# A two-layer conditioned transformer on eight cores: work at the stage boundaries taken by token tile, and the second layer's rotation moved ahead of its norm

**Profile.** One profiled execution on the slowest core, in us unless ns is written; L12 is line 12 of the kernel. 1 busy time (PEld: TensorE's weight loads), 2 busy tenths in 40 slices (PEclk: granted clock), 3 DMA queues, 4 the chain that ended last, 5 costly groups with the idle time before them and its releaser, 6 DMA issues.

```text
span 487.6 us, 6177 instructions; the slowest of 8 cores (483.9 to 487.6 us)
## 1 busy us (share of the span) xinstructions
PE 454.2 (93%) x2286; PEld 301.4 (62%) x2286; DVE 291.3 (60%) x345; ACT 203.3 (42%) x332; POOL 126.4 (26%) x134
## 2 busy tenths in 40 slices
PE   1889999999998999999989997989999989999996
PEld 0667664333475888888847764433336668888874
DVE  2367845769764855553436878768775566614225
ACT  2261135578426632522355234456683564102000
POOL 6430005023232700200145789631622200000000
PEclk9999999999997999999999999689999999999999
DMA  7959922544407093243052043364622334300002
GB/s 223 282 128 247 209 52 77 130 101 120 173 11 250 0 266 123 88 139 121 0 181 90 9 112 68 84 137 162 136 89 87 128 131 143 117 0 0 1 0 86
DMA packets 30759, 54.87 MB, mean 113 GB/s; under 512 B 3637, under 2 KB 4917, under 8 KB 30730
## 3 DMA queue, kind: packets, MB, share of 16 engines
q1 hardware_dynamic: 29722, 54.40, 39.3%
q10 hardware_dynamic: 1008, 0.08, 0.2%
HBM read 40.71 MB, written 1.05 MB: 86 GB/s over the span
## 4 chain that ended last, share of the span: by engine, by line
PE 60%; issue 16%; DVE 7%; POOL 5%; ACT 4%; DMA 3%; POOLq 3%; DVEq 1%; SPq 1%; ACTq 0%
PE psum L616 10%; PE psum L617 9%; PE psum L618 9%; PE psum L759 6%; PE psum L767 5%; PE psum L749 4%; PE psum L731 4%; DMA raw<-in_qk 3%; PE psum L629 3%; PE psum L630 3%; PE psum L631 3%; POOL sinv L1151 2%; DVE row_max L1085 2%; POOLq L1150 2%; ACT probs L937 2%
## 5 line engine op out<-in xcount | busy, mean ns | idle before, releaser
L1085 DVE TENSOR_REDUCE row_max<-psum 128x2 f32<-128x1024 f32 x64 | 75.0, 1215 | 17.9 <-PE psum L731 17.9
L937 ACT ACTIVATE probs<-psum 128x512 f32<-128x512 f32 x128 | 66.1, 604 | 38.5 <-PE psum L749 38.5
L616 PE MATMUL psum<-h_high,w_high 128*128 128x512 f32 (+1 forms) x184 | 74.2, 403 | 4.4 <-DVE h_low L1061 4.4
L617 PE MATMUL psum<-h_low,w_high 128*128 128x512 f32 (+1 forms) x184 | 73.0, 397 | 0.0
L618 PE MATMUL psum<-h_high,w_low 128*128 128x512 f32 (+1 forms) x184 | 72.7, 395 | 0.0
L616 PEld LDWEIGHTS psum<-h_high,w_high 128*128 128x128 f32 (+1 forms) x184 | 34.9, 190 | 15.6 <-issue 5.8
L629 PE MATMUL psum<-stacks,qk 128*128 128x512 f32 (+1 forms) x108 | 42.3, 392 | 0.2 <-DVE stacks L472 0.2
L630 PE MATMUL psum<-stacks,qk 128*128 128x512 f32 (+1 forms) x108 | 42.1, 390 | 0.0
L631 PE MATMUL psum<-stacks,qk 128*128 128x512 f32 (+1 forms) x108 | 42.0, 389 | 0.0
L749 PE MATMUL psum<-stacks 98*128 98x512 f32 x128 | 40.6, 437 | 0.3 <-DVE row_max L1085 0.2
L472 DVE TENSOR_TENSOR w_low<-raw,w_high 128x2048 fp32r<-128x2048 f32 (+2 forms) x16 | 38.1, 2385 | 4.5 <-ACT w_high L460 3.9
(11 more groups left out here) (133 smaller groups left out, 749.7 us busy)
## 6 DMA issues: line engine op xcount, KB each, us to landing
raw<-in_mod SPq DMA_DIRECT2D x12, 1024.0 KB, 5.4
stacks<-qk SPq DMA_DIRECT2D x96, 128.0 KB, 2.6
raw<-in_a SPq DMA_DIRECT2D x6, 1024.0 KB, 6.1
raw<-in_down SPq DMA_DIRECT2D x6, 1024.0 KB, 6.7
raw<-in_qk SPq DMA_DIRECT2D x4, 1024.0 KB, 12.8
raw<-in_v SPq DMA_DIRECT2D x2, 1024.0 KB, 7.4
raw<-in_proj SPq DMA_DIRECT2D x2, 1024.0 KB, 7.9
raw<-in_g SPq DMA_DIRECT2D x2, 1024.0 KB, 5.7
```

The costliest lines, as they stand in the source:

```text
L616: pe.matmul(target, sh, mh, start=(i == 0), stop=False)
L617: pe.matmul(target, sh, ml, start=False, stop=False)
L937: act.activation(probs[:, kt % 2, h, :], bank[b], ACT.Exp, scale=SCALE).then_inc(*exped.post((l, g, kt, h)))
L1085: dve.tensor_reduce(row_max[:, g % 2, heads, qt], psum[:, b:b + 2, :], AX.X, ALU.max).then_inc(*max_read.post((l, g, qt, pair)))
```

**Starting point.**

| | before |
|---|---|
| time, median of 3 runs | 489.26 us |
| the profiled execution's own time, and its span | 489.39 us, 487.6 us |
| PE busy | 454.2 us (93%) |
| DVE busy | 291.3 us (60%) |
| ACT busy | 203.3 us (42%) |
| POOL busy | 126.4 us (26%) |
| span of the eight cores | 483.9 to 487.6 us |
| mean granted TensorE clock of the eight cores | 0.975 to 0.989 |

**Task.**

```python
# layer 0
shift_msa, scale_msa, gate_msa, shift_mlp, scale_mlp, gate_mlp = split(silu(c) @ w_ada + b_ada, 6)
q, k, v = (layernorm(x) * (1 + scale_msa) + shift_msa) @ w_qkv      # 16 heads of 32
x = x + gate_msa * (softmax(q @ k.T / sqrt(32)) @ v @ w_proj + b_proj)
x = x + gate_mlp * (gelu((layernorm(x) * (1 + scale_mlp) + shift_mlp) @ w_fc1 + b_fc1) @ w_fc2 + b_fc2)
# layer 1: rmsnorm in place of layernorm, six vectors from c @ ada_w.T + ada_b
q, k, v = (rmsnorm(x) * (1 + scale) + shift) @ qkv_w.T
q, k = rmsnorm(q, q_norm_w), rmsnorm(k, k_norm_w)                   # within each head of 32
q, k = rotate(q, positions), rotate(k, positions)                   # pairs of features, 15 angles
x = x + gate * (softmax(q @ k.T / sqrt(32)) @ v @ proj_w.T + proj_b)
x = x + gate * ((silu(h @ w1.T) * (h @ w3.T)) @ w2.T)               # h from rmsnorm(x), hidden size 1365
```

**Patch.** In `tail`, steps are ordered tile by tile, the first two tiles of the projection are finished ahead of the last two, and fewer `occupy` steps are left. All adds of `update` are on VectorE. The copies of the conditioning rows are a step of their own (`mod_copy`) with two buffers. In layer 1 the rotation is done before the norm's factor is multiplied in (`norm`); six of the eight norm factors (three pairs) come from a square root on ScalarE and a reciprocal with one correcting step on VectorE, two still from GpSimd's power; all rotation of the second half of the heads is on GpSimd; row maxima and V products take other places. In the attention loop the reciprocal of the softmax sums is taken from 16 columns between two transposes on VectorE, in place of two reciprocals of 256 columns.

```diff
-        rows = [("mod_rows", l, shift, b), ("mod_rows", l, scale, b + 1), ("mod_rows", l, gate_of, b + 1)]
-        outs = [("mod_out", l, shift, b + 2), ("mod_out", l, scale, b), ("mod_out", l, gate_of, b + 3)]
+        rows = [("mod_rows", l, j, b + i) for i, j in enumerate((shift, scale, gate_of))]
+        copies = [("mod_copy", *r[1:]) for r in rows]
+        outs = [("mod_out", l, shift, b + 3), ("mod_out", l, scale, b), ("mod_out", l, gate_of, b + 1)]
         if stage == 1:
 
             s = [product[0], update[0], product[1], stats[0], update[1], product[2], apply[0], stats[1], update[2], turn[0],
-                 product[3], apply[1], stats[2], turn[1], update[3], apply[2], turn[2], rows[0], rows[1], outs[0], stats[3],
-                 ("occupy", 3, b), outs[1], apply[3], ("occupy", 2, b + 1), rows[2], ("occupy", 2, b), turn[3], outs[2],
-                 ("occupy", 5, b + 1)]
+                 product[3], apply[1], stats[2], turn[1], rows[0], rows[1], update[3], stats[3], apply[2], copies[0], turn[2],
+                 outs[0], copies[1], rows[2], outs[1], copies[2], ("occupy", 2, b + 2), apply[3], turn[3], outs[2],
+                 ("occupy", 3, b)]
         else:
-            s = [*product, update[0], update[1], stats[0], update[2], stats[1], rows[0], update[3], apply[0], rows[1],
-                 outs[0], stats[2], ("occupy", 3, b), turn[0], apply[1], outs[1], stats[3],
-                 ("occupy", 6 if stage == 0 else 2, b + 1), turn[1], apply[2], apply[3],
-                 rows[2], turn[2], ("occupy", 1, b), turn[3], outs[2], ("occupy", 4, b + 1)]
+            s = [*product, update[0], stats[0], update[1], stats[1], update[2], apply[0], copies[0], turn[0], rows[0], rows[1],
+                 stats[2], update[3], apply[1], turn[1], outs[0], copies[1], apply[2], stats[3], turn[2], outs[1], rows[2],
+                 copies[2], apply[3], turn[3], outs[2], ("occupy", 3, b + 2)]
...
-            s += Q(0, 0) + Q(0, 1) + [("rms", 0, 0), ("split", ("v", 1, 0), "parts", "dve")] + Q(0, 2)
-            s += [("rms", 0, 1), ("rope", 0, 0), ("rms", 0, 2)] + Q(0, 3) + [("rope", 0, 1), ("rms", 0, 3)] + Q(1, 0) + [("rope", 0, 2)]
-            s += [Q(1, t)[0] for t in range(1, TT)] + [("rope", 0, 3), ("rms", 1, 0), ("square", 1, 1)]
-            s += [("occupy", 14, 4), q(0), k(0), ("stack", l, 0), ("rms", 1, 1), ("square", 1, 2), v(0), maximum(0, 0), v(1), ("rms", 1, 2),
-                  ("square", 1, 3), maximum(0, 1), ("rms", 1, 3), v(2), maximum(0, 2), q(1), k(1), maximum(0, 3),
-                  ("exp_table", l)]
-            s += [v(3), ("rows", l, 0, next(ring)), ("stack", l, 1), maximum(1, 0), ("rope", 1, 1), ("rope", 1, 2),
-                  ("rope", 1, 3), ("occupy", 7, O_BANK), maximum(1, 1)]
+            s += [("split", ("v", 1, 0), "parts", "pool")] + Q(0, 0) + [("rms", 0, 0), ("rope", 0, 0)]
+            s += Q(0, 1) + [("rms", 0, 1), ("rope", 0, 1)] + Q(0, 2) + [("rms", 0, 2), ("rope", 0, 2), ("norm", 0, 0)]
+            s += Q(0, 3) + [("rms", 0, 3), ("root", 0, 1), ("rope", 0, 3), ("norm", 0, 1), ("root_inverse", 0, 1),
+                            ("norm", 0, 2), ("norm", 0, 3)]
+            s += Q(1, 0) + [("rms", 1, 0), ("rope", 1, 0)] + Q(1, 1) + [("rms", 1, 1), ("rope", 1, 1), ("root", 1, 0), v(0)]
+            s += [("occupy", 2, 0), q(0), k(0), ("stack", l, 0)] + Q(1, 2) + [("root_inverse", 1, 0), ("norm", 1, 0), ("norm", 1, 1)]
+            s += [maximum(0, 0), ("rms", 1, 2), ("rope", 1, 2)] + Q(1, 3) + [maximum(0, 1), ("rms", 1, 3), ("rope", 1, 3)]
+            s += [("root", 1, 1), v(1), q(1), k(1), ("stack", l, 1), maximum(0, 2), ("exp_table", l), v(2), maximum(0, 3)]
+            s += [("root_inverse", 1, 1), ("norm", 1, 2), ("norm", 1, 3), ("rows", l, 0, next(ring)), maximum(1, 0)]
+            last_v = v(3)
 
             q, k, v, maximum = products(l, iter([2, 3] * 2))
             pair = lambda g, qt, i: ("max", l, g, qt, i)
-            quads = {(0, 0): [pair(1, 2, 0)], (0, 1): [pair(1, 3, 0)], (0, 2): [("rows", l, 1, 0)],
-                     (0, 3): [maximum(2, 0)], (1, 0): [pair(2, 2, 0)], (1, 1): [pair(2, 3, 0)],
-                     (1, 2): [("rows", l, 2, 0), q(3), k(3)], (1, 3): [pair(3, 0, 1)], (2, 0): [pair(3, 2, 0)], (2, 1): [pair(3, 3, 0)]}
-            pairs = {(0, 0): [pair(1, 2, 1)], (0, 1): [pair(1, 3, 1), ("rope", 1, 0)], (0, 2): [q(2), k(2)],
-                     (0, 3): [maximum(2, 1)], (1, 0): [pair(2, 2, 1)], (1, 1): [pair(2, 3, 1)], (1, 2): [pair(3, 0, 0)],
+            quads = {(0, 0): [pair(1, 1, 0), pair(1, 1, 1), pair(1, 2, 0), last_v],
+                     (0, 1): [pair(1, 2, 1), pair(1, 3, 0), pair(1, 3, 1)], (0, 2): [("rows", l, 1, 0), q(2), k(2)],
+                     (0, 3): [maximum(2, 0), maximum(2, 1)], (1, 0): [pair(2, 2, 0)], (1, 1): [pair(2, 3, 0)],
+                     (1, 2): [("rows", l, 2, 0), q(3), k(3)], (1, 3): [pair(3, 0, 1)], (2, 0): [pair(3, 2, 0)],
+                     (2, 1): [pair(3, 3, 0)]}
+            pairs = {(1, 0): [pair(2, 2, 1)], (1, 1): [pair(2, 3, 1)], (1, 2): [pair(3, 0, 0)],
                      (1, 3): [maximum(3, 1)], (2, 0): [pair(3, 2, 1)], (2, 1): [pair(3, 3, 1)], (2, 2): [("rows", l, 3, 0)]}
...
-                early = 1 if (l, g, kt) == (1, 0, 2) else 3
+                early = 1 if (l, g, kt) == (1, 0, 2) else 4 if (l, g, kt) == (1, 0, 0) else 3
                 s += [("scores", l, g, kt, h) for h in range(GH)] + ahead[:early]
-                if (g, kt) in ((0, 0), (0, 1)):
-                    s += [("occupy", 3, S_BANK)]
+                if (l, g, kt) in ((0, 0, 0), (0, 0, 1), (1, 0, 1)):
+                    s += [("occupy", 3 - l, S_BANK)]
...
-                    s += [[("o_copy", l, g - 1), ("inverse", l, g - 1, 0)], [("inverse", l, g - 1, 1), ("scale", l, g - 1)],
+                    s += [[("o_copy", l, g - 1), ("inverse", l, g - 1)], [("scale", l, g - 1)],
...
-        part, final = ([("proj", l, t, *chunks) for t in range(TT)] for chunks in ((0, DC - 1), (DC - 1, DC)))
-        s += tail(2 * l, part[0:3] + final[0:1] + part[3:4] + final[1:])
+        s += [("inverse", l, NG - 1), ("scale", l, NG - 1), ("o_split", l, NG - 1)]
+
+        s += tail(2 * l, [("proj", l, 0, 0, DC - 1), ("proj", l, 1, 0, DC - 1), ("proj", l, 0, DC - 1, DC),
+                          ("proj", l, 1, DC - 1, DC), ("proj", l, 2, 0, DC), ("proj", l, 3, 0, DC)])
...
-            return "pool" if half and t else "dve"
+            return "pool" if half else "dve"
 
         def rope(engine, half, t, others):
 
             nat = qk_nat[half][:, t, :]
-            heads = nat.rearrange("p (h d) -> p h d", d=HD)
-            engine.tensor_tensor(heads, heads, sinv[:, half * TT + t, :].unsqueeze(2).to_broadcast([P, HEADS, HD]),
-                                 ALU.mult)
-            engine.drain()
             pairs = nat.rearrange("p (s h a e) -> p s h a e", s=2, e=2, a=PAIRS)
-            neighbours = others[:].rearrange("p (s h a e) -> p s h a e", s=2, e=2, a=PAIRS)
+            neighbours = others.rearrange("p (s h a e) -> p s h a e", s=2, e=2, a=PAIRS)
+            engine.wait_ge(*nat_ready.at((half, t)))
             for e in range(2):
                 engine.tensor_tensor(neighbours[:, :, :, :, e], pairs[:, :, :, :, 1 - e],
                                      swap[:, t, :, :, e].unsqueeze(2).to_broadcast([P, 2, HEADS // 2, PAIRS]), ALU.mult)
             wide = nat.rearrange("p (s h d) -> p s h d", s=2, d=HD)
+            engine.wait_ge(*squared.at((half, t)))
             engine.drain()
             engine.tensor_tensor(wide, wide, turn[:, t, :, :, :].rearrange("p s a e -> p s (a e)").unsqueeze(2)
                                  .to_broadcast([P, 2, HEADS // 2, HD]), ALU.mult)
             engine.drain()
-            return engine.tensor_tensor(nat, nat, others[:], ALU.add)
-
-        def adder(s, t):
-
-            return "pool" if s == 0 and t % 2 == 0 else "dve"
+            engine.tensor_tensor(nat, nat, others, ALU.add)
+            engine.drain()
+
+        def normalise(engine, half, t):
+
+            engine.wait_ge(*(inv_by_power.at((half, t)) if (half, t // 2) == (0, 0) else inv_by_root.at((half, t // 2))))
+            heads = qk_nat[half][:, t, :].rearrange("p (h d) -> p h d", d=HD)
+            return engine.tensor_tensor(heads, heads, sinv[:, half * TT + t, :].unsqueeze(2)
+                                        .to_broadcast([P, HEADS, HD]), ALU.mult)
...
+                elif kind == "root":
+                    half, pair = step[1:]
+                    i = half * TT + 2 * pair
+                    act.wait_ge(*sum_ready.at((half, 2 * pair + 1)))
+                    act.activation(root[:, i:i + 2, :], ssum[:, i:i + 2, :], ACT.Sqrt, bias=eps[:]
+                                   ).then_inc(*root_ready.post((half, pair)))
...
-                    if s_copy(g):
-                        act.wait_ge(*summed.at((l, g, TT - 1)))
```

(115 more changed lines are left out.)

24 lines of the change are left out of this document (9 added, 15 removed).

**After the run.** New time over old: 1.0201, so slower.

The changed kernel takes 499.64 us (median of 4 runs, 499.21 to 500.21) against 489.54 us for the kernel before in the same comparison: 1.0201 times as long, with a 95% interval of 1.0182 to 1.0220. It is slower by 10.1 us where 12 us of gain were forecast.

The account below looks back on a forecast made before the run. TensorE was taken to bound the kernel, 454.2 of 487.6 us busy. Gains of 5 + 2.5 + 0.5 + 3 + 1.5 + 1.5 + 0.5 = 14.5 us, less 2.5 for new waits, left 12: 477.3 us, between 470.5 and 485.

Parts of the forecast that it names:

- The boundary after layer 0's attention: Last projection product to next real product: 14.6 us falls to about 9.5 with tile-by-tile order, a gain of 5 us.
- the boundary after the feed-forward half: After layer 0's feed-forward part, which was interleaved before: a gain of 0.5 us.
- The attention loop of layer 1: In the loop VectorE and ScalarE get lighter, but TensorE waits little there: a gain of 0.5 us at most.
- The boundary after layer 1's attention: Same form as after layer 0's attention but a shorter gap, taken as half: a gain of 2.5 us.
- Six powers go, so the wait of 2.1 us and the filler beside it go: Layer 1's start: six of GpSimd's eight powers go, removing the transposes' 2.1 us wait and most filler: 3 us gain.
- VectorE loses the maxima of one tile, so the gaps shrink by 1.5: Layer 1's start: VectorE loses one tile's maxima and a weight split, so gaps up to 304 shrink by 1.5 us.
- 1.5 us of clock back: Behind layer 1's early gaps, slow clock costs 3 and 1.8 us; fewer gaps return 1.5 us.
- New waits take back 2.5 us: New waits for the tile order and for GpSimd's longer rotations take 2.5 us off the gain.
- The stated way to the other side: Less filler lowers the clock at boundaries and layer 1's start; loop maxima delay first scores: 491 us; slower given 0.06.

**Why the prediction was wrong.**

The forecast was 477.3 us, 12 us faster; the kernel takes 499.64 us, 10.1 us slower. The main cause is the order of work at the start of layer 1. The last V product (12 matmuls) and the row maxima of one tile were moved from ahead of the first attention scores to behind them. TensorE then had nothing to do while the last maxima went into the operand stack, and its clock fell. With that product and those maxima put back alone the kernel took 490.23 us, 9.4 us less. The second cause is that the first rotated q and k come late, partly since GpSimd now rotates while VectorE does: with GpSimd held back as well, the time is 486.01 us, 13.6 us less than the changed kernel.

- **The boundary after layer 0's attention: right in kind, too large.** The forecast was 14.6 us down to 9.5. It went to 11.7 us, and the stretch from the last sums on is 3.4 us shorter. Three tiles were to be through before the last projection product ends. Only the first was scaled by then (at 138.00, the product ends at 140.07): the second was ready at 140.37 and stood until 142.12 behind a copy on ScalarE, and the last tile's statistics stood 2.1 us behind a small step on VectorE that waits for TensorE. Nor had the projection before finished all tiles together, as was said: the first tile's update started at 137.56 there, 4 us ahead of the last product's end. The part up to layer 1's first product, with the boundary after the feed-forward half, gave 0.7 us, where 0.5 was said. The attention loop of layer 1 gave 0.2 us from the third group of heads on, where 0.5 at most was said.
- **The boundary after layer 1's attention: wrong sign.** It was taken as half of the first, 2.5 us of gain, from its shape alone. It lost 1.2 us. In ScalarE's fixed order a copy of a conditioning row stands ahead of the squaring that a tile's norm begins with, and waits 3.25 us for a TensorE product that comes after all projection products. In layer 0 the same copy waits 2.81 us, but there the statistics are VectorE's, and only a tile's scaling stands behind it. This was read from the trace and not tried by itself.
- **"Six powers go, so the wait of 2.1 us and the filler beside it go": the step that failed first.** The powers did leave: GpSimd does 2 instead of 8. But VectorE's own chain of sums, rotations and norms in front of the first transposes was never added up. It ran from 260.1 to 281.2 us before, with only 3.8 us of waiting for GpSimd in it, and from 255.0 to 277.0 us after, with none. Taking out the waits and a weight split of 2.28 us was made up for by the new root correction, by a first pair of VectorE's products that took 3.27 us where the like takes 0.75, and by about 3.6 us more under GpSimd's rotation. The 3.6 us are shown: with GpSimd held back they are gone, and the kernel took 497.22 us, 2.4 us less. The long pair runs beside a weight split of 4.62 us that the change gave to GpSimd; that this split is its cause was not tried. In front of the transposes TensorE lost one of eight products (2.7 us) and 12 of 14 filler transposes (1.3 us), and the chain grew by 0.9 us: 2.1 + 2.7 + 1.3 + 0.9 = 7.0 us of waiting instead of 2.1.
- **"VectorE loses the maxima of one tile, so the gaps shrink by 1.5": the step that cost most.** Those maxima and the product were what TensorE did while the last maxima went through VectorE, ScalarE and a store into the operand stack. Without them TensorE waits 1.67 and 4.24 us, where it did not wait at these two places before. Behind the second wait the clock is at half, and the moved product takes 5.3 us (307.36 to 312.69) where twelve such matmuls take about 3.0. Work was counted as a load to be rid of; it was cover.
- **"1.5 us of clock back": wrong sign.** The mean granted clock from layer 1's first product to the transposes of the third group of heads fell from 0.92 to 0.82. With both waits filled by 94 more idle transposes it stands at 0.97, and the kernel takes 494.96 us: 4.7 us of the loss are the clock. It is a consequence of the waits: without the extra filler, but with the two waits shortened, it is at 0.89.
- **"New waits take back 2.5 us": far too small.** TensorE's idle time in that same stretch grew from 5.1 to 16.3 us, 11.2 us.
- **The stated way to the other side** named the falling clock and maxima beside a V product in the loop, and gave 491 us and 0.06. It saw the falling clock and the place, but not the size and not the mechanism: the first scores were held up by the store of the maxima's low part, 4.24 us, with no work left in front of them, and not by the maxima inside the loop. A chance of 0.91 for faster was far too much while the largest rebuilt stretch had not been laid out engine by engine.

The rest of the change is a gain, if a small one: with layer 1's start as it was and everything else changed, the kernel took 487.29 us, 0.9947 times the kernel before (0.9928 to 0.9966).

One piece of the 4.24 us was not tried alone. VectorE had the maxima's low part ready at 298.8 us, but the queue that stores it was busy until 299.5 with twelve stores for the stack of the second group of heads, which had been placed ahead of it:

```profile
291.83 7.68 SPq L591 DMA_DIRECT2D stacks<-qk  x12
299.56 0.59 SPq L601 DMA_DIRECT2D stacks<-max_high  x1
300.20 0.59 SPq L601 DMA_DIRECT2D stacks<-max_low  x1
```

In the kernel before, these twelve stores came after the two for the maxima. The order may account for up to 300.20 - 298.8 = 1.4 us of the wait, an estimate from these rows; that is argued from the trace, not shown.

**What to carry to other kernels.**

Before work is moved off the stretch in front of a long chain between engines, list what the busiest engine has to do while that chain runs; here 2.7 us of product and a few maxima behind the chain instead of in front cost 9.4 us, with the clock that fell during the wait. When a slow operation is taken off one engine, add up the next engine's own chain, since that is what will be waited for. Each in-order queue (ScalarE with its copies, the queue of stores) is to be checked for a step that waits for late work while ready work stands behind it.

**What the runs showed of the hardware.**

- Most of VectorE's instructions with two SBUF operands grow when GpSimd rotates at the same time: 1.20 us in place of 0.69 for 128x512, and two of them 2.40 us in place of 1.29. With GpSimd held back they are at 0.69 and 1.29 us again. VectorE's sums of one operand kept their 0.63 to 0.69 us. GpSimd's own products grew too, 1.52 us against 1.28. The Trainium skill, SBUF — State Buffer, section "Who interferes with whom", says that a VectorE instruction with two SBUF inputs contends with a GpSimd instruction that reads SBUF. The times with and without GpSimd at work agree with it. The same section says that `tensor_scalar` can enter a mode in which it contends too, when its operands meet the conditions. Here one of 128x32 took 1.08 us in place of 0.18; whether it was in that mode no run shows. The runs show that GpSimd's work at the same time is the cause, and not through which port. A pair of VectorE's products that takes 0.75 us took 3.27 us beside a weight split of 4.62 us on GpSimd, which was seen in the trace and not tried apart.
- VectorE's transpose of a 128x512 tile, from PSUM, took 0.71 us, and a reciprocal of 128x16 took 0.26 us; two reciprocals of 128x256 had taken 3.4 us. With a second transpose the three small operations take 1.85 us, about half.
- After a wait of 7.0 us the clock was at 0.50 when the work began again, and after 4.24 us likewise. The second time it stayed there for 10 us: TensorE kept waiting for short times (1.42 us at most) up to 307.36 us and then worked without a pause to 312.2 us. After a wait of 3.4 us, with GpSimd held back, the clock fell a little behind the wait, to 0.50 in 277 to 279 us; after the 2.1 us in the kernel before it stayed at 1.00. With 6.7 us of nothing but filler transposes in place of the first wait, the clock stayed at 1.00 and each matmul of the products behind them took 0.39 us, as at full clock, where 0.63 us had been measured behind the wait.
